# A GRU's condition part made one block earlier, its scan factors in an array of their own, two other pieces of work reordered

## What was changed

It does four things. The condition part is computed in the feed-forward block: its four matmuls stand after the last feed-forward product and ahead of the last transposes on TensorE, and its VectorE chain is spread between the steps of the feed-forward's end. The states lie in an array of their own; the scan's factors get a small array of two slots, and one VectorE write per step copies the new state there. In attention the first two parts of W come ahead of the bound of the largest value, and the rest later. In the routed layer the rows that pick an expert are made after unit 4 and not ahead of the router's scores.

```diff
# attention, VectorE (TensorE's two small products move from groups 3, 5 to 5, 7)
                     if g == 3:
+                        part_w(0)
+                    if g == 5:
+                        part_w(1)
+                    if g == 6:
                         bound_largest()
-                    if g == 5:
+                    if g == 7:
                         find_factors()
-                    if g in (6, 7):
-                        part_u(g - 6)
-                    if 12 <= g < 16:
-                        part_w(g - 12)
+                    if g in (12, 13):
+                        part_w(g - 10)
+                    if g in (14, 15):
+                        part_u(g - 14)
# feed-forward, TensorE
                 pe.wait_ge(ff_copied, W)
+                pe.wait_ge(rec.loaded, 48)
+                for n, (a, z) in enumerate(((0, 512), (512, 3 * D))):
+                    for k in range(2):
+                        mm = pe.matmul(PS[0:B, n, 0:z - a], rec.cond[:, k, :], rec.Cv[:, k, a:z], start=(k == 0), stop=(k == 1))
+                mm.then_inc(v_mm, 1)
                 for t in range(W):
                     pe.wait_ge(x_out, t + 1)
# feed-forward, VectorE
                     add_bias_out(t)
+                dve.wait_ge(rec.loaded, 48)
+                dve.tensor_scalar(rec.bias[:], rec.bias[:], rec.SUMS, None, ALU.mult).then_inc(v_step, 1)
+                dve.memset(rec.V1[:], 0.0)
+                dve.wait_ge(v_mm, 1)
+                dve.wait_ge(v_step, 1)
+                for n, (a, z) in enumerate(((0, 512), (512, 3 * D))):
+                    ins = dve.scalar_tensor_tensor(rec.V[:, a:z], PS[0:B, n, 0:z - a], rec.SUMS, rec.bias[:, a:z], ALU.mult, ALU.add)
+                ins.then_inc(v_step, 1)
                 ask_length(HALF, W)
+                dve.wait_ge(v_step, 2)
+                dve.tensor_copy(rec.V1[0:B, :], rec.V[:]).then_inc(v_step, 1)
                 clamp_length(HALF, W)
...
                     dot(t)
+                dve.wait_ge(v_step, 3)
+                dve.tensor_tensor(rec.V[:], rec.V[:], rec.V1[0:B, :], ALU.subtract).then_inc(v_step, 1)
                 ask_gained(HALF, W)
+                dve.wait_ge(v_step, 4)
+                dve.tensor_copy(rec.VM[:], rec.V[:]).then_inc(v_step, 1)
                 ask_tangent, ask_scale = factors(HALF, W)
                 ask_tangent()
+                dve.wait_ge(v_step, 5)
+                dve.tensor_copy(rec.V1[32:32 + B, :], rec.VM[:])
                 ask_scale()
+                dve.tensor_tensor(rec.V1[64:64 + B, :], rec.V[:], rec.VM[:], ALU.subtract)
# recurrence: the four matmuls (L1767 to L1770) and VectorE's chain (L1893, L1899 to L1914) go out
-        HS = sb("states", [P, 8 * CH + 1, 2, B, 3])
+        HS = sb("states", [P, 8 * CH + 1, 2, B])
+        F3 = sb("reset_factors", [P, 2, 2, B, 3])
...
-                dve.memset(HS[:, :, :, :, 0:2], 0.0).then_inc(h_ready, 1)
+                dve.memset(HS[:, 0, :, :], 0.0).then_inc(h_ready, 1)
+                dve.memset(F3[:], 0.0)
...
                         dve.tensor_tensor(new, ZN[:], KEEP[:], ALU.add).then_inc(h_ready, 1)
+                        dve.tensor_tensor(F3[:, (s + 1) % 2, :, :, 1], ZN[:], KEEP[:], ALU.add)
                         dve.wait_ge(h_ready, at + 1)
                         dve.tensor_tensor(HP[:, 1, :, :], new, HP[:, 0, :, :], ALU.subtract).then_inc(hb_ready, 1)
# routed layer, VectorE: L2211 to L2217 become make_rows()
+                        if i == 0 and u == 4:
+                            make_rows()
```

More of the change, by code:

```diff
@@ L623, with __init__ @@
     TOP = 229344
-    def __init__(self, nc, w_x, u_h, c_v, cond_t, loaded):
-        self.w_x, self.u_h, self.c_v, self.cond_t, self.loaded = w_x, u_h, c_v, cond_t, loaded
+    CLEAR = 176512
+    def __init__(self, nc, w_x, u_h, c_v, b_v, cond_t, loaded):
+        self.w_x, self.u_h, self.c_v, self.b_v, self.cond_t, self.loaded = w_x, u_h, c_v, b_v, cond_t, loaded
+        self.bias = nc.alloc_sbuf_tensor_at("gru_bias", [B, 3 * D], F32, offset=self.CLEAR)
+        self.V = nc.alloc_sbuf_tensor_at("v_sum", [B, 3 * D], F32, offset=self.CLEAR + 3072)
+        self.V1 = nc.alloc_sbuf_tensor_at("v_parts", [2 * 32 + B, 3 * D], BF16, offset=self.CLEAR - 1536)
+        self.VM = nc.alloc_sbuf_tensor_at("v_middle", [B, 3 * D], BF16, offset=self.CLEAR - 3072)
         at = self.TOP - 6144
@@ L833, in between @@
                     i, n = g // 16, g % 16
-                    if g == 3:
+                    if g == 5:
                         pe.wait_ge(largest_ready, 1)
                         pe.transpose(bank(7, 0, P)[0:1, :], rec.largest[:, 2:3], ident[:]).then_inc(largest_mm, 1)
-                    if g == 5:
+                    if g == 7:
                         pe.wait_ge(largest_ready, 2)
@@ L1252, in feed_forward @@
         x_out, x_turned, x_copied = sem("x_out"), sem("x_turned"), sem("x_copied")
+        v_mm, v_step = sem("v_mm"), sem("v_sum_step")
         def at(kind, n):
@@ L1267, in _ @@
                 sp.dma_start(rec.cond[:], rec.cond_t.rearrange("(k p) b -> p k b", p=P)).then_inc(rec.loaded, 16)
+                sp.wait_ge(h_turned, W)
+                sp.dma_start(rec.bias[:], rec.b_v.rearrange("(a n) -> a n", a=1).broadcast_to([B, 3 * D])).then_inc(rec.loaded, 16)
             @block.tensor
@@ L1684, in hyperbolic_block, with gru @@
             feed_forward(nc, b_f1, b_f2, ada, X, flat_qkv, C, XU, XT, ident, residual, ff_in, counts, rec)
-def gru(nc, b_v, rec, XT, ident_bf, w_next, next_parts, router):
+def gru(nc, rec, XT, ident_bf, w_next, next_parts, router):
     NEXT = 1024
@@ L1708, in gru @@
         XR = sb("x_rest", [P, 2, CH * B])
[L1709 to L1713, removed]
+        U, Wx, V1, SUMS = rec.U, rec.Wx, rec.V1, rec.SUMS
         pick = sb("pick_batch", [2 * 32 + B, CH, B], BF16)
-        HS = sb("states", [P, 8 * CH + 1, 2, B, 3])
+        HS = sb("states", [P, 8 * CH + 1, 2, B])
+        F3 = sb("reset_factors", [P, 2, 2, B, 3])
         HP = sb("state_parts", [P, 2, 2, B], F16)
@@ L1730, in gru @@
         PS = ctx.enter_context(nc.psum_tensor("gate_sums", [P, 2, 3, 512], F32))
-        bias_in = sem("gru_bias_in")
-        prep, v_mm, v_ready, v_clear = sem("gru_prep"), sem("v_mm"), sem("v_ready"), sem("v_clear")
+        v_ready = sem("v_ready")
         r_mm, z_mm, n_mm = sem("r_mm"), sem("z_mm"), sem("n_mm")
@@ L1753, in _ @@
             def _(sp):
-                sp.dma_start(bias[:], b_v.rearrange("(a n) -> a n", a=1).broadcast_to([B, 3 * D])).then_inc(bias_in, 16)
                 router.load(sp)
@@ L1765, in _ @@
             def _(pe):
[L1766 to L1770, removed]
                 def condition(half, g, m):
@@ L1792, in _ @@
                     if n == X_PIECES:
-                        pe.wait_ge(v_ready, 4)
+                        pe.wait_ge(v_ready, 2)
                     piece(0, *where)
@@ L1852, in _ @@
                         act.wait_ge(r_mm, i * BODY + s + 1)
-                        act.activation(HS[:, s, :, :, 2], gate(half, 1)[:, t, :, :], ACT.Sigmoid, scale=1.0 / SUMS).then_inc(r_ready, 1)
+                        act.activation(F3[:, s % 2, :, :, 2], gate(half, 1)[:, t, :, :], ACT.Sigmoid, scale=1.0 / SUMS).then_inc(r_ready, 1)
                         act.wait_ge(z_mm, i * BODY + s + 1)
@@ L1880, in _ @@
                     split_x(0, n)
-                dve.memset(HS[:, :, :, :, 0:2], 0.0).then_inc(h_ready, 1)
+                dve.memset(HS[:, 0, :, :], 0.0).then_inc(h_ready, 1)
+                dve.memset(F3[:], 0.0)
                 dve.memset(HP[:], 0.0).then_inc(ha_ready, 1)
                 dve.memset(KP[:], 0.0).then_inc(ka_ready, 1)
+                dve.memset(pick[:], 0.0).then_inc(v_ready, 1)
                 for terms in (RP, ZP):
@@ L1886, in _ @@
                     dve.memset(terms[:, :, :, 1], 0.0)
+                dve.wait_ge(v_ready, 1)
+                for rows in ROWS:
+                    ins = dve.tensor_copy(pick[rows], ident_bf[rows, rows].unsqueeze(1).broadcast_to([B, CH, B]))
+                ins.then_inc(v_ready, 1)
                 dve.memset(Z3[:, :, :, 0], 0.0)
@@ L1892, in _ @@
                 dve.sem_inc(zb_ready, 1)
[L1893 to L1914, removed]
                 for n in range(4):
@@ L1940, in add_states @@
                     xs = XT[:, k, bass.ds(i * BODY * B + block * N * B, N * B)].rearrange("p (t b) -> p t b", b=B)
-                    states = HS[:, block * N + 1:block * N + N + 1, k, :, 1]
+                    states = HS[:, block * N + 1:block * N + N + 1, k, :]
                     dve.scalar_tensor_tensor(xs, states, undo, xs, ALU.mult, ALU.add).then_inc(x_added, 1)
@@ L1947, in _ @@
                         at = i * BODY + s + 1
-                        old, new, gated = HS[:, s, :, :, 1], HS[:, s + 1, :, :, 1], HS[:, s, :, :, 2]
+                        old, new, gated = HS[:, s, :, :], HS[:, s + 1, :, :], F3[:, s % 2, :, :, 2]
                         dve.wait_ge(r_ready, at)
```

(16 more changed lines are left out.)

## The program it belongs to

```python
vz = video @ C_z + b_z          # the condition part: one [4, 256] per gate
vr = video @ C_r + b_r
vh = video @ C + b
def step(h, xs):
    xzt, xrt, xht = xs          # x @ W_z, x @ W_r, x @ W
    z = sigmoid(xzt + h @ U_z + vz)
    r = sigmoid(xrt + h @ U_r + vr)
    hh = tanh(xht + r * h @ U + vh)
    h_new = (1.0 - z) * h + z * hh
# next layer: s = sigmoid(router(x)), the top 2 of 8 experts per token, gates_full = one_hot * gate
```

## Where the time went without the edit

| | |
|---|---|
| median of 3 runs (lowest, highest) | 2180.52 us (2178.91, 2181.42) |
| profiled execution, its span | 2179.31 us, 2177.5 us |
| busy share of the span | PE 93%, PEld 74%, DVE 72%, ACT 39% |
| granted clock, us 460 to 482 and 482 to 486 | 1.00 |
| granted clock, us 486 to 504 (PE idle) | 0.55 |
| granted clock, us 512 to 516.2; 516.2 to 518.6 | 0.62; 1.00 |
| granted clock, us 600 to 1500 (recurrence) | 0.50 |
| recurrence, first and last step's reset sigmoid starts | 523.28 us, 1541.57 us |
| picking rows made on DVE (L2211 to L2216) | from 1550.81 us; the next DVE work (L2218) at 1554.24 us |

### Profiler output for the unedited kernel

The page is one execution under the profiler, slowest core; times in us unless marked ns, Lnnn a source line. Parts: engine busy times, 40 slices in busy tenths (PEclk is TensorE's granted clock), DMA queues, the critical chain, the costliest instruction groups (busy, mean ns, idle before and its releaser), DMA issues. The chain is left out here.

```text
span 2177.5 us, 77128 instructions
## 1 busy us (share of the span) xinstructions
PE 2031.4 (93%) x31893; PEld 1602.4 (74%) x31893; DVE 1571.1 (72%) x8091; ACT 840.7 (39%) x2976; POOL 0.2 (0%) x4
## 2 busy tenths in 40 slices
PE   6799866876999999999999999999899999899998
PEld 3423225764888888888888888888677777678887
DVE  5876576667888888888888888887665555665665
ACT  1477654464333333333333333333222122356664
POOL 0000000000000000000000000000000000000000
PEclk9989978995555555555555555555799999999999
DMA  2000100000000000000000000000100000021320
GB/s 105 31 6 1 40 1 27 1 1 12 13 14 14 9 14 14 9 13 14 9 13 14 14 9 13 4 4 4 40 1 1 1 0 1 2 78 39 116 78 39
DMA packets 25592, 44.55 MB, mean 20 GB/s; under 512 B 4244, under 2 KB 17172, under 8 KB 24984
## 3 DMA queue, kind: packets, MB, share of 16 engines
q1 hardware_dynamic: 25240, 39.62, 5.5%
HBM read 37.52 MB, written 2.10 MB: 18 GB/s over the span
## 5 line engine op out<-in xcount | busy, mean ns | idle before, releaser
L1780 PE MATMUL gate_sums<-x_parts,w_x_parts 128*128 128x64 bf16 x2304 | 271.0, 229 | 0.5 <-DVE x_parts L1875 0.5
L1853 ACT ACTIVATE states<-gate_sums 128x8 f32<-128x8 f32 x512 | 92.7, 181 | 426.7 <-PE gate_sums L1803 426.7
L1803 PE MATMUL gate_sums<-kept_parts,u_parts 128*128 128x4 f16 x6144 | 246.0, 168 | 0.1
L1803 PE MATMUL gate_sums<-state_parts,u_parts 128*128 128x4 f16 x6144 | 245.3, 168 | 0.0
L1803 PEld LDWEIGHTS gate_sums<-kept_parts,u_parts 128*128 128x128 f16 x6144 | 203.6, 105 | 25.0
L1803 PEld LDWEIGHTS gate_sums<-state_parts,u_parts 128*128 128x128 f16 x6144 | 213.9, 105 | 0.0
L1803 PE MATMUL gate_sums<-reset_terms,u_parts 128*128 128x4 f16 x4096 | 191.3, 169 | 3.9 <-DVE reset_terms L1951 1.4
L1803 PE MATMUL gate_sums<-fresh_terms,u_parts 128*128 128x4 f16 x4096 | 191.3, 169 | 1.7 <-DVE fresh_terms L1964 0.9
L1803 PEld LDWEIGHTS gate_sums<-fresh_terms,u_parts 128*128 128x128 f16 x4096 | 148.5, 105 | 48.9 <-DVE fresh_terms L1964 2.0
L1803 PEld LDWEIGHTS gate_sums<-reset_terms,u_parts 128*128 128x128 f16 x4096 | 148.5, 105 | 40.9 <-DVE reset_terms L1951 10.5
L1858 ACT ACTIVATE fresh_factors<-gate_sums 128x8 f32<-128x8 f32 x512 | 92.8, 181 | 210.6 <-PE gate_sums L1803 210.6
(11 more groups left out here) (479 smaller groups left out, 4330.3 us busy)
## 6 DMA issues: line engine op xcount, KB each, us to landing
e_weights_raw<-in_l SPq DMA_DIRECT2D x16, 1024.0 KB, 7.4
next_weights<-in_l SPq DMA_DIRECT2D x28, 256.0 KB, 2.7
x_tokens<-in_x SPq DMA_DIRECT2D x1, 2048.0 KB, 12.2
qkv<-in_l SPq DMA_DIRECT2D x2, 1024.0 KB, 6.8
next_raw<-in_l SPq DMA_DIRECT2D x2, 1024.0 KB, 6.8
out_t<-xt SPq DMA_DIRECT2D x2, 1024.0 KB, 3.9
w_ada_sb<-in_l SPq DMA_DIRECT2D x1, 1536.0 KB, 6.8
xt<-in_l SPq DMA_DIRECT2D x2, 768.0 KB, 6.7
```

Source lines behind the costliest of these rows:

```text
L1780: pe.matmul(gate(half, g)[:, :, m, :], Wx[:, wp, k, w], XP[:, half, xp, k, :].rearrange("p (t b) -> p t b", b=B), start=(m + k + wp + xp = ...
L1803: mm = pe.matmul(out[:, m, :], U[:, u, k, w], columns[:, k, :], start=False, stop=last, skip_group_check=True)
L1853: act.activation(HS[:, s, :, :, 2], gate(half, 1)[:, t, :, :], ACT.Sigmoid, scale=1.0 / SUMS).then_inc(r_ready, 1)
```

## Timing with the edit

About level: a run takes 0.25% less time than it did.

| | before | after |
|---|---|---|
| median of 18 runs (lowest, highest) | 2180.31 us (2178.89, 2182.61) | 2174.74 us (2173.38, 2176.14) |
| span of the profiled execution | 2177.5 us | 2172.7 us |
| ratio | | 0.9975, 95% interval 0.9968 to 0.9981 |

What follows compares the result with a forecast made beforehand. A barrier stands between blocks, so the prediction summed each place by itself: -1.5 (attention) + 3.9 (feed-forward's end) - 5 (recurrence's start) - 3.9 (routed layer) = -6.5 us, so 2174.0 us, range 2169 to 2179.5.

Steps and rivals of the forecast that it cites:

- Attention: Attention: TensorE's idle 2.49 us for the largest value goes, VectorE still late to group 4's copy; 1.5 us gained.
- Feed-forward's end: End of feed-forward: four matmuls delay ScalarE's copies, estimated 2.6 us, two VectorE subtractions 1.3 us; 3.9 us lost.
- Recurrence's start: Start of recurrence: 4.36 us of matmuls and a 3.09 us wait go, projections slow to nearly 4 us; about 5 us gained.
- Steps: Recurrence's steps: the added write fits into VectorE's 0.19 us wait between the state's write and the low part; 0 counted.
- The 15 us feared: Recurrence's 512 steps: strongest way to slower, the added write delaying each low part by 0.03 us costs 15 us, giving 2189 us.
- Routed layer: Routed layer: TensorE's 2.39 us wait before its first second product goes, an estimated 1.5 us more from the clock; 3.9 us gained.

## Looking back

### Why the prediction was right, and where one step was wrong

The kernel became 5.6 us faster (2180.31 to 2174.74 us); 6.5 us and a time of 2174.0 us were forecast. **The main cause is two places that no longer wait for preparatory work**: the routed layer, where the router's scores stood behind rows for picking experts, and the recurrence's start, where the condition part stood ahead of and behind the projections; the second gain was mostly paid back at the feed-forward's end. In one pair of traces these are -3.7, -5.2 and +3.6 us, of 4.8 us less span. The last two repeat in every trace of the same code; the first depends on the clock.

- **Attention, forecast 1.5 us gained: wrong in size.** The step that failed is "I count only 1.5 us gained". The wait of 2.49 us for the largest value went and a wait of 1.84 us came one group later, so TensorE was 1.86 us ahead for a while; but the stage took 203.16 us against 202.54. Behind an equal wait of 2.24 us the granted clock fell from 1.00 to 0.50 after the change and stayed at 1.00 before. That fall isn't the work of the new order of VectorE's pieces: with the old order put back into the changed kernel it came too, and the changed kernel profiled a second time had it elsewhere and took 201.79 us. Between profiles with about as much time at half clock in this stage the new order is 0.3 to 0.8 us shorter (203.16 and 202.96 us against 203.41; 201.79 and 201.72 against 202.54), about half of the forecast at most. With the old order the whole kernel ran at 0.9978 of the time before (0.9969 to 0.9988), with the new one at 0.9975 and 0.9981, so the times can't tell 1.5 us from nothing, and what the order is worth on average stays open. The Trainium skill, "TensorE: Matmul & The Clock Gate", section "What's actually happening", says of the slow matmuls at a start that they are "run-variable", the same kernel showing different counts; the two profiles of one kernel here, 203.16 and 201.79 us, fit that, though their slow matmuls stand behind waits amid the work.
- **Feed-forward's end, forecast 3.9 us lost: right, 3.6 us.** 2.74 us are the four matmuls ahead of the transposes for which ScalarE's copies wait (2.6 had been estimated), 0.9 us the subtractions on VectorE (1.3 estimated). With the matmuls put behind the first eight transposes this stretch fell from 33.3 to 30.6 us and the kernel took 0.9957 of the time before; the 0.9 us left over 29.7 us fit the subtractions, which no run took away by themselves.
- **Recurrence's start, forecast 5 us gained: right, 5.15 us, with some luck in the sum.** The projections did run at half clock, 4.02 us where they had 2.27 at full clock: the condition matmuls had kept TensorE busy ahead of them, and taking these away took the fast clock along. With the condition part put back the projections took 2.27 us again, the start took 10.72 us and the kernel 0.9990 of the time before; the 0.7 us from there to the 11.40 us of the kernel before came with the shorter writing of zeros, 0.17 us for 1.78. The terms named in the forecast add up to 5.7 us (4.36 and 3.09 less 1.75). It left out that TensorE, with no matmuls of its own there, first waits for VectorE's split of x, until 1.20 us into the stage, and that a later wait of 0.53 us for the next split goes as well.
- **Steps, forecast 0 for one more VectorE write in each: right as far as can be seen.** The low part of the state starts 0.193 us behind the state's write on average where it was 0.197, and 511 steps took 1016.1 to 1018.7 us in seven profiles with the added write, 1018.29 in the one without. The 15 us feared if the write delayed each low part did not come.
- **Routed layer, forecast 3.9 us gained: right in kind, and in size only where TensorE's clock rises early.** In the first pair of profiles it was 3.7 us: the wait of 2.39 us and the half clock behind it are gone, and the rows made beside unit 4 hold nothing up, as TensorE has no wait in the units that follow. What the rows cost ahead of the scores depends on TensorE's clock as the layer begins. Where it rose 4.2 to 5.8 us into the layer, the routed and gated layers took 628.6 to 629.1 us with the rows moved and 632.8 in the kernel before. Where it rose 9.5 us or more into the layer, they took 630.7 and 631.1 us with the rows moved and 631.5 with the rows put back ahead of the scores, where TensorE came later and waited only 0.86 us. With the rows put back the kernel took 2175.63 us, 0.9988 of the time before, 1.5 to 2.8 us above the changed kernel, with intervals that overlap.

### What to carry to other kernels

Work that only prepares (constants, zeros, selection rows) goes off the start of a stage and into one whose engines wait anyway, but in each engine's order behind what the next engine waits for: here the same four matmuls cost 2.7 us ahead of eight transposes and nothing behind them. Cut two traces at the same instructions and compare stage by stage; take stages that repeat to 0.05 us at their word, and for those that scatter with the clock profile the same kernel twice, and compare executions whose clock rose and fell alike, before a microsecond is explained.

### What the runs showed of the hardware that was not expected

TensorE's clock falls behind short waits, and not each time: over the eight profiles of this study it fell behind the wait of 2.24 us at one and the same group of the attention in three (the changed kernel's first profile, the one with attention's old order and the one with the condition part put back) and stayed at 1.00 in five, the kernel before and the changed kernel's second profile among them. Behind another wait of 2.24 us, at 228 to 231 us, it fell in all eight; what decides is not shown. The same attention instructions took 200.17 to 203.16 us in six profiles, and the clock rose anywhere from 4.2 to 10.9 us into the routed layer. Taking TensorE's work away ahead of a stage can cost part of what it saves: without the 4.36 us of condition matmuls the projections behind them took 4.02 us and not 2.27, and with these matmuls put back 2.27 again.
